# Attention and routed experts on one core: the value-times-output matrix from three half-precision products in quarter tiles of the array, and gathers that skip empty slots

## The chip, the core and the metric

The kernel runs on one core of one Trainium2 chip. The metric is the device time of one launch in microseconds (us), the median of three runs. The engines are TensorE (PE in the rows, its weight loads PEld), VectorE (DVE), ScalarE (ACT), GpSimd (POOL) and SyncE (SP), which here only issues DMAs.

## What is computed

For 16 batches of 1024 tokens of width 512: layer norm, cross attention of 8 heads of 64 to a context of 64 rows, a residual sum, a second layer norm, and then a shared two-layer network plus a mixture of 32 experts, of which each token takes 4. An expert holds at most 512 tokens.

```python
x = x + xattn(layernorm(x), ctx, Wq, Wk, Wv, Wo, bo)
# xattn: softmax(q k' / 8) v, heads side by side, @ Wo + bo
X = layernorm(x)
scores = sigmoid(X @ gate_w.T);  idx = top_k(scores + bias, 4)
w = scores[idx] / sum(scores[idx])
# slots in token order, C = 512 to an expert; what does not fit is dropped
h = silu(xe @ W1[e]) * (xe @ W3[e]);  ye = h @ W2[e]
out = sum(w * ye) + shared_ffn(X);  x = x + out
```

## The kernel before

**Token stage.** The tokens go through in 128 tiles of 128. One loop of steps, written out for each engine, staggers the work: in step n the scores of tile n-8, the softmax of the same tile, the mix of tile n-10, the second layer norm of tile n-13 and so on. The order on an engine is the order of the code. Two steps in four (called up steps here, n mod 4 = 1 and 2) carry the upward half of the shared network (L523), the other two (down steps, n mod 4 = 3 and 0) its downward half (L533). PE runs scores (L481), mix (L496), router (L513), network, and one piece of preparation.

Preparation folds weights into the context of a batch, so that attention needs two products to a tile: A = Wq K' of 512x512 (chunks 0 to 3 of a batch, L577), and M = V Wo (chunks 4 to 7, L585), one chunk in each step n = 8b + 1 + j of batch b. A chunk j is written by PE in step n (`prep_chunk`), and read in step n+1 by ACT, which rounds it (`a_h` L751, `m_h` L755), and by DVE, which keeps the rest (`a_l`, `m_l` L1222). Chunk 4+p of M is one f32 product of a 128x128 matrix `vbd` (V of the two heads of pair p in the two diagonal blocks, zeros elsewhere) with the 128x512 slice p of `wo_sb`; chunk 4 adds the bias `bo` through `head0` (L588). All of it goes through one bank of PSUM, `PREP_ps`.

K and V come for two batches at once (`kv`, L562, into the same bank): K in step 16bp - 1 and V in step 16bp + 3 of pair bp, read by ACT at L798 into `kbd` and `vbd`. From the largest V and Wo a power of two is found: `v_bound` (DVE, step 16bp+4), a sum over the partitions on PE (`bound_sum`) and `scales` (DVE, both step 16bp+5). It scales M when it is read out of PSUM.

The probabilities are split in two f16 parts (`p_h` ACT, `p_l` DVE L1254), turned by two DMA transposes (`turn_probabilities`, SP, L398, to `pt_h` and `pt_l`), and mixed in the next step. On SP they stand behind the store and the two transposes of a normalized tile (L383, L391), which wait for ACT's `x` (L822).

**Expert stage.** The router files each token's number into `slot_table`; slots that nobody takes keep numbers of 512 extra rows behind the tokens. For expert e, POOL gathers its 512 rows with four indirect DMAs (`gather`, L1507, ring of 6), PE turns them and runs both halves of the network (L1570, L1544, L1584), DVE weighs the result into `ye` (L1693, ring of 4), and POOL adds it to `out` with four more indirect DMAs (`scatter`, L1519). In a step POOL issues scatter(n-5) and then gather(n). A scatter waits until the one before it has landed (`added`).

Of the kernel before, what the change touches and what calls it, by code (L numbers as in the profile page):

```python
# [99 lines left out]
def kv_job(n):  # L100

    for bp in range(PAIRB):
        for q in range(2):
            if n == max(16 * bp - 1, 0) + 4 * q:
                return bp, q
    return None, None


def bound_job(n):

    for bp in range(PAIRB):
        if n == max(16 * bp - 1, 0) + 4 + (bp > 0):
            return bp
    return None
# [19 lines left out]
def tokens_and_experts(nc, x, xT, ctxT, wqT, wk, wv, wo, bo, gateT, bias, w1, w3, w2, sw1T, sw3T, sw2T, out, x2aug, table):  # L134
    stack = ExitStack()
    with stack:
# [14 lines left out]
        wo_sb = sb("wo_sb", [P, PAIRS, D], F32)  # L151
        kbd = sb("kbd", [P, 2, PAIRS, P], F32)
        vbd = sb("vbd", [P, 2, PAIRS, P], F32)
# [43 lines left out]
        wo_max = sb("wo_max", [P, 1], F32)  # L197
        bo_max = sb("bo_max", [P, 1], F32)
# [30 lines left out]
        S_ps, O_ps, BOUND_ps = [pb("S_ps0"), pb("S_ps1")], pb("O_ps"), pb("BOUND_ps")  # L229
# [9 lines left out]
        head_set, mean_set, wq_ready, bo_hi_set, bo_ready = sem("head_set"), sem("mean_set"), sem("wq_ready"), sem("bo_hi_set"), sem("bo_ready")  # L239
# [6 lines left out]
        mean_q = xr[:, 13, 0:PAIRS]  # L246

# [46 lines left out]
        def prep_bank(b, j):  # L294
            if b:
                return PREP_ps
            return (PREP_ps, U_ps, G_ps, O_ps, U_ps, G_ps, O_ps, U_ps)[j]
# [35 lines left out]
        with nc.Block() as block:  # L333
            @block.sync
            def _(sp):
# [4 lines left out]
                def load_tokens(g, k):  # L340
# [5 lines left out]
                    if g == 3 and k == 0:  # L346
                        sp.wait_ge(bo_ready, 1)
                        sp.wait_ge(wq_ready, PAIRS)
# [7 lines left out]
                def set_up():  # L356
# [7 lines left out]
                    sp.dma_start(wo_sb[:, :, :], wo.rearrange("(c p) d -> p c d", p=P)).then_inc(wo_loaded, 16)  # L364
# [12 lines left out]
                    sp.wait_ge(zero_set, 4)  # L377
# [90 lines left out]
            def _(pe):  # L468
# [97 lines left out]
                def prep_chunk(b, j):  # L566

                    bank = prep_bank(b, j)
                    evicted = b * 8 + j if b else (0 if j < KD else j - 2)
                    after(pe, prep_hi, evicted)  # L570
                    after(pe, prep_lo, evicted)
                    pe.wait_ge(kv_read, kv_jobs_until(b * 8 + j + 1) if b or j != KD - 1 else 1)
                    if j < KD:
                        if b == 0 and j == 0:
                            pe.wait_ge(wq_ready, PAIRS)
                        for p in range(PAIRS):
                            last = pe.matmul(bank[:, p * P:(p + 1) * P], wqc[:, p, j * P:(j + 1) * P],  # L577
                                             kbd[:, b % 2, p, :], start=True, stop=True)
                    else:
                        p = j - KD  # L580
                        if b == 0 and p == 0:
                            pe.wait_ge(wo_loaded, 16)
                            pe.wait_ge(bo_ready, 1)
                            pe.wait_ge(head_set, 2)
# [1178 lines left out]
```

## Time and profile before

| | |
|---|---|
| median of 3 runs | 1815.99 us (1815.87 to 1816.35) |
| profiled execution, its own time | 1819.74 us |
| its span | 1817.9 us |
| PE / DVE / ACT / POOL busy, share of the span | 91% / 77% / 59% / 69% |
| token stage (steady part) | about 100 to 1200 us, 16 steps in 156 us |
| passage from tokens to experts | about 1200 to 1366 us |
| expert stage | 1366 us to the end, 12.8 us to an expert |
| slots filled / all slots | 6,900 / 16,384 (the reference's router on its inputs) |
| empty slots of experts 6 to 31 | 7,948 of 13,312 |

The profile is of one execution. A row of a timeline has the start and the duration in us, the engine, the line, the operation and what it writes from what; in brackets stands the idle time of the engine before it and what ended it. A matmul's duration includes its way through the array, so the next one starts before it ends: the distance of the starts is what it costs. An f32 matmul is shown as two records.

### The profile page before, as it was taken

What the parts mean: (1) busy time and instruction counts of PE and PEld (TensorE: products, weight loads), DVE (VectorE), ACT (ScalarE), POOL (GpSimd) and SP (SyncE); (2) the same over time, 40 slices, a digit from 0 to 9 for tenths busy, and PEclk for the clock granted to TensorE, in tenths of its full rate; (3) what the DMA queues carried; (4) which work ended last, traced back from release to release, by engine and by line L of the source; (5) the groups of instructions that cost most, each with busy time, mean ns of one, the idle gap of its engine ahead of it and who ended that gap; (6) DMA issues with size and microseconds to landing.
All of it is one profiled execution on the core that took longest, in us unless ns stands there. A gap on an engine that the chain in (4) does not pass through costs nothing.

```text
span 1817.9 us, 31703 instructions
## 1 busy us (share of the span) xinstructions
PE 1654.4 (91%) x8928; PEld 1037.0 (57%) x8928; DVE 1390.9 (77%) x3486; ACT 1073.4 (59%) x2376; POOL 1257.8 (69%) x1105
## 2 busy tenths in 40 slices
PE   6999999999999999999999999997518999999991
PEld 5566666666566666666666566664304555555550
DVE  5679978978997897899789789997505777777771
ACT  5777767767777677677677677764203444444440
POOL 2337777766777777777777777777473787777864
PEclk8999999999999999999999999999759999999996
DMA  7657856666776666677566666666557999999885
GB/s 248 150 130 185 181 151 165 162 158 155 183 177 160 157 169 154 173 175 177 150 150 172 161 172 162 174 155 136 144 168 193 221 234 219 236 211 192 171 137 71
DMA packets 474531, 311.00 MB, mean 171 GB/s; under 512 B 338672, under 2 KB 381426, under 8 KB 474356
## 3 DMA queue, kind: packets, MB, share of 16 engines
q1 hardware_dynamic: 429300, 239.03, 51.2%
q0 software_dynamic: 45056, 69.93, 20.6%
q8 instruction: 73, 1.20, 0.3%
q14 instruction: 102, 0.84, 0.2%
HBM read 135.06 MB, written 110.17 MB: 135 GB/s over the span
## 4 chain that ended last, share of the span: by engine, by line
PE 45%; issue 20%; DVE 14%; ACT 7%; POOL 6%; DMA 3%; another core or an unknown queue 2%; SPq 1%; DVEq 0%; ACTq 0%; POOLq 0%
PE S_ps L481 10%; PE O_ps L496 9%; PE G_ps L523 4%; PE U_ps L523 4%; POOL out L1519 3%; PE GE_ps L1544 3%; PE UE_ps L1544 3%; POOL rows L1507 2%; PE YE_ps L1584 2%; PE PREP_ps L577 2%; DMA out<-ye,idx_far 2%; PE PREP_ps L562 2%; DVE top_s L1240 2%; DVE x_l L1190 1%
## 5 line engine op out<-in xcount | busy, mean ns | idle before, releaser
L897 POOL DMA_INDIRECT slot_table<-tok_line,slot x480 | 510.1, 1063 | 131.8 <-issue 128.0
L906 POOL TENSOR_TENSOR xt_l<-xt,xt_h 128x512 fp32r<-128x512 f32 x128 | 166.2, 1298 | 172.9 <-ACT xt_h L744 172.9
L781 ACT ACTIVATE prob<-S_ps,rs 128x512 f32<-128x512 f32 x128 | 88.0, 688 | 260.5 <-DVE S_ps L1246 157.2
L481 PE MATMUL S_ps<-a_h,xt_h 128*128 128x512 f32 x512 | 222.1, 434 | 0.6 <-DVE m_l L1222 0.6
L496 PE MATMUL O_ps<-m_h,pt_h 128*128 128x512 f16 x512 | 196.2, 383 | 7.7 <-DMA pt_l<-p_l 5.9
L481 PE MATMUL S_ps<-a_h,xt_l 128*128 128x512 f32 x512 | 200.7, 392 | 0.0
L481 PE MATMUL S_ps<-a_l,xt_h 128*128 128x512 f32 x512 | 200.6, 392 | 0.0
L496 PE MATMUL O_ps<-m_l,pt_h 128*128 128x512 f16 x512 | 194.8, 380 | 0.0
L496 PE MATMUL O_ps<-m_h,pt_l 128*128 128x512 f16 x512 | 194.7, 380 | 0.0
L921 POOL TENSOR_TENSOR prob<-prob,rsum 128x512 f32<-128x512 f32 x128 | 135.7, 1060 | 80.6 <-DVE rsum L1277 67.1
L1519 POOL DMA_INDIRECT out<-ye,idx_far x80 | 126.0, 1575 | 50.8 <-issue 31.3
L1636 ACT ACTIVATE xe_h<-TE_ps 128x512 f16<-128x512 f32 x128 | 75.7, 593 | 99.5 <-PE TE_ps L1570 39.3
L1682 DVE TENSOR_TENSOR xe_l<-TE_ps,xe_h 128x512 f16<-128x512 f32 x128 | 87.7, 687 | 47.3 <-issue 40.1
L481 PEld LDWEIGHTS S_ps<-a_h,xt_h 128*128 128x128 f32 x512 | 97.0, 189 | 30.0 <-issue 11.4
L1190 DVE TENSOR_TENSOR x_l<-x,x_h 128x512 f16<-128x512 f32 x126 | 89.7, 712 | 31.1 <-ACT x_h L832 22.7
L1584 PE MATMUL YE_ps<-down_w,he_h 128*128 128x512 f32 x256 | 110.8, 433 | 0.6 <-DVE he_l L1676 0.6
L481 PEld LDWEIGHTS S_ps<-a_l,xt_h 128*128 128x128 f32 x512 | 96.8, 189 | 24.4 <-issue 7.7
L1618 ACT ACTIVATE the<-GE_ps 128x512 f32<-128x512 f32 x64 | 38.2, 597 | 120.5 <-PE GE_ps L1544 88.4
L481 PEld LDWEIGHTS S_ps<-a_h,xt_l 128*128 128x128 f32 x512 | 96.4, 188 | 21.4
L1519 POOL DMA_INDIRECT out<-ye,idx_near x48 | 76.4, 1592 | 42.4 <-DVE ye L1693 26.7
L1570 PE MATMUL TE_ps<-ident_r,rows 128*128 128x128 f32 x512 | 67.0, 256 | 42.2 <-DVE xe_l L1682 33.8
L1693 DVE TENSOR_SCALAR ye<-YE_ps,rows 128x512 f32<-128x512 f32 x128 | 95.3, 745 | 10.8 <-PE YE_ps L1584 7.3
(242 smaller groups left out, 4800.8 us busy)
## 6 DMA issues: line engine op xcount, KB each, us to landing
xt<-in_xT SPq DMA_DIRECT2D x128, 256.0 KB
xr<-in_x SPq DMA_DIRECT2D x64, 512.0 KB, 3.8
x2aug<-x SPq DMA_DIRECT2D x128, 256.0 KB
out<-xr SPq DMA_DIRECT2D x64, 512.0 KB, 3.1
up_more<-in_w SPq DMA_DIRECT2D x36, 256.0 KB
slot_table<-tok_line,slot POOLq DMA_INDIRECT x512
up_w<-in_w SPq DMA_DIRECT2D x28, 256.0 KB
down_more<-in_w SPq DMA_DIRECT2D x18, 256.0 KB
```

What stands on the lines that cost most here:

```text
L481: last = pe.matmul(S_ps[t % 2][:, :], left[:, kc, :], right[:, b % 2, kc, :], start=(m == 0), stop=(m == 3 * KD - 1))
L496: last = pe.matmul(O_ps[:, :], left[:, t % 2, p, :], right[:, b % 2, p, :], start=(m == 0), stop=(m == 3 * PAIRS - 1))
L523: last = pe.matmul(bank[:, :], up_sb[:, kc, w0 + c * P:w0 + (c + 1) * P], part[:, g % 2, kc, :], start=(m == 0), stop=(m == 2 * KD - 1))
L781: act.activation(prob[:, t % 2, :, :], S_ps[t % 2][:, :].rearrange("p (h j) -> p h j", h=H), ACT.Exp, scale=rs[:, q % 2, 0, t % 2:t % 2 + ...
L897: pool.indirect_dma_start(table, bass.IndirectOffsetOnAxis(ap=slot[:, g % 2, i, q:q + 1], axis=0), tok_line[:, g % 2, i, :], None, bounds_ ...
L906: pool.tensor_tensor(xt_l[:, t % 2, :, :], xt[:, t % 2, :, :], xt_h[:, t % 2, :, :].bitcast(F32), ALU.subtract).then_inc(xt_lo, 1)
L921: pool.tensor_tensor(prob[:, t % 2, :, :], prob[:, t % 2, :, :], rsum[:, :].unsqueeze(2).to_broadcast([P, H, SKV]), ALU.mult).then_inc(pro ...
L1190: dve.tensor_tensor(split_rows(t)[1][:, :], x2[:, t % 2, :], split_rows(t)[0][:, :], ALU.subtract).then_inc(x2_lo, 1)
L1519: pool.indirect_dma_start(out, bass.IndirectOffsetOnAxis(ap=index(e, c), axis=0), ye[:, e % 4, c, :], None, bounds_check=TOKENS + PAD - 1, ...
L1544: last = pe.matmul(bank[:, :], up_set(e)[:, kc, w0 + c * P:w0 + (c + 1) * P], part[:, e % TURNED, kc, :], start=(n == 0), stop=(n == 2 * K ...
L1584: last = pe.matmul(YE_ps[i % 2][:, :], part[:, e % 2, c, i * P:(i + 1) * P], down_w[:, e % 2, c, :], start=(n == 0), stop=(n == 2 * KI - 1))
L1693: dve.tensor_scalar(ye[:, e % 4, i, :], YE_ps[i % 2][:, :], w, None, ALU.mult).then_inc(y_read, 1)
```

## The change

1. **M.** `vbd` is gone. V is kept without zeros in `v_raw` and split, already scaled, in two f16 parts `v_h` (ACT) and `v_l` (DVE); Wo is scaled by a power of two and split once into `wo_h` and `wo_l`. A pair of chunks is now made in one step from twelve f16 products of 64x64 by 64x512: three products (`v_h wo_h`, `v_l wo_h`, `v_h wo_l`) of each of four heads, where even heads lie in partitions 0 to 63 and odd ones in 64 to 127, and the two pairs go to output partitions 0 to 63 and 64 to 127. Even heads write `PREP_ps`, odd ones a second bank `ODD_ps` (which was `BOUND_ps`). Steps 8b+5 and 8b+7 carry two chunks, 8b+6 and 8b+8 none. A's columns are written in the order even heads, odd heads, to match.
2. **Reading M.** The scale is in already, so `m_h` is a plain copy and `m_l` a plain subtraction.
3. **Order.** V comes in step 16bp+1 instead of 16bp+3 (first pair: 2 for 4), `v_bound` in 16bp+2 instead of 16bp+4 (first pair: 3 for 4), `bound_sum` and `scales` in the step after it, the split of V in the step after that. `scales` has a sixth step, `v_scale`.
4. **Setup.** Wo is loaded into memory that `x2t_h` uses later. Its power of two and its two parts are made at the start (ACT 128x2048 and DVE 128x2048).
5. **Gathers.** From the 7th expert on the bounds check is 512 lower, so an empty slot moves no row; what the ring held there is computed with and added to rows that are cut off.

```diff
 def kv_job(n):
-            if n == max(16 * bp - 1, 0) + 4 * q:
+            if n == max(16 * bp - 1, 0) + 2 * q:
 def bound_job(n):
-        if n == max(16 * bp - 1, 0) + 4 + (bp > 0):
+        if n == 16 * bp + 2 + (bp == 0):
...
 def prep_chunk(b, j):
+                    if j in (KD + 1, KD + 3):
+                        return
...
-                        last = pe.matmul(bank[:, :], vbd[:, b % 2, p, :], wo_sb[:, p, :], start=True, stop=(p > 0))
+                    if j == KD:
+                        pe.wait_ge(v_split, b // 2 * 2 + 4)
+                        pe.wait_ge(head_set, b // 2 + 3)
+                    for k, (left, right) in enumerate(((v_h, wo_h), (v_l, wo_h), (v_h, wo_l))):
+                        for half in range(2):
+                            pair = (j - KD) + half
+                            rows = slice(half * SKV, (half + 1) * SKV)
+                            for odd in range(2):
+                                c = slice(odd * DH, (odd + 1) * DH)
+                                last = pe.matmul(prep_bank(b, j + odd)[rows, :], left[c, b % 2, pair, :], right[c, pair, :],
+                                                 start=(k == 0), stop=(k == 2 and (odd > 0 or j > KD)))
...
 act, step:
-                            act.wait_ge(scale_step, b // 2 * 5 + 4)
-                            act.activation(m_h[:, b % 2, j - KD, :], prep_bank(b, j)[:, :], ACT.Identity,
-                                           scale=m_scale[:, b // 2 % 2:b // 2 % 2 + 1]).then_inc(prep_hi, 1)
+                            act.activation(m_h[:, b % 2, m_chunk(j), :], prep_bank(b, j)[:, :], ACT.Copy).then_inc(prep_hi, 1)
+                    bp = bound_job(n - 2)
+                    if bp is not None:
+                        if bp == 0:
+                            act.wait_ge(maxima, 5)
+                            act.activation(wo_h[:, :, :], wo_raw, ACT.Identity, scale=wo_power[:, 1:2]).then_inc(v_split, 1)
+                        act.wait_ge(scale_step, bp * 6 + 6)
+                        after(act, prep_done, bp * 16)
+                        act.activation(v_h[:, :, :, :], v_raw[:, :, :, :], ACT.Identity, scale=v_scale[:, :]).then_inc(v_split, 1)
...
+                def v_low(bp):
+                    if bp == 0:
+                        dve.wait_ge(v_split, 1)
+                        dve.scalar_tensor_tensor(wo_l[:, :, :], wo_raw, wo_power[:, 1:2], wo_h[:, :, :], ALU.mult,
+                                                 ALU.subtract).then_inc(v_split, 1)
+                        dve.wait_ge(head_set, 2)
+                    after(dve, prep_done, bp * 16)
+                    dve.wait_ge(scale_step, bp * 6 + 4)
+                    for r in (0, 32):
+                        last = dve.tensor_scalar(head0[r:r + 1, 0:DH], ones_f[r:r + 1, 0:DH], m_scale[r:r + 1, bp % 2:bp % 2 + 1],
+                                                 None, ALU.mult)
+                    last.then_inc(head_set, 1)
+                    dve.wait_ge(v_split, bp * 2 + 3)
+                    dve.scalar_tensor_tensor(v_l[:, :, :, :], v_raw[:, :, :, :], v_scale[:, :], v_h[:, :, :, :], ALU.mult,
+                                             ALU.subtract).then_inc(v_split, 1)
...
 def gather(e):
-                    bounds_check=TOKENS + PAD - 1, oob_is_err=False).then_inc(landed, 16)
+                    bounds_check=(TOKENS if e >= RING else TOKENS + PAD) - 1, oob_is_err=False).then_inc(landed, 16)
```

PE at the end of an up step 8b+5, where the first part of M is made. Before:

```order
L523 MATMUL U_ps<-x2t_l,up_sb 128x512
L585 MATMUL PREP_ps<-wo_sb,vbd 128x512
L588 MATMUL PREP_ps<-bo_parts,head 128x512
L481 MATMUL S_ps<-a_h,xt_h 128x512
```

The same place in the changed kernel (`x2t_h` and `up_sb` belong to the shared network, `head` to the bias):

```order
L606 MATMUL PREP_ps<-wo_h,v_h 64x512
L606 MATMUL ODD_ps<-wo_h,v_h 64x512
L606 MATMUL PREP_ps<-wo_h,v_h 64x512
L606 MATMUL ODD_ps<-wo_h,v_h 64x512
L606 MATMUL PREP_ps<-wo_h,v_l 64x512
L606 MATMUL ODD_ps<-wo_h,v_l 64x512
L606 MATMUL PREP_ps<-wo_h,v_l 64x512
L606 MATMUL ODD_ps<-wo_h,v_l 64x512
...
L609 MATMUL PREP_ps<-bo_parts,head 128x512
L492 MATMUL S_ps<-a_h,xt_h 128x512
```

One f32 product of 128 columns has become twelve f16 ones of 64, which alternate between the two banks; they do the work of this step's chunk and the next one's.

ACT in step 16bp+4, before:

```order
L744 ACTIVATE xt_h<-xt 128x512
L751 ACTIVATE a_h<-PREP_ps 128x512
L822 ACTIVATE x<-xr,nb,rs 128x512
L832 ACTIVATE x_h<-x 128x512
```

and in the changed kernel:

```order
L767 ACTIVATE xt_h<-xt 128x512
L774 ACTIVATE a_h<-PREP_ps 128x512
L786 ACTIVATE v_h<-v_raw,v_scale 128x512
L854 ACTIVATE x<-xr,nb,rs 128x512
L864 ACTIVATE x_h<-x 128x512
```

The split of V stands ahead of `x`, for which SP's queue waits.

DVE at the start of the program (setup steps 5 and 6), in the changed kernel; before, neither `wo_l`, `head` nor `v_l` stood between `a_l<-O_ps` and the first `m_l`:

```order
L1275 TENSOR_TENSOR a_l<-O_ps,a_h 128x512
L1094 SCALAR_TENSOR_TENSOR wo_l<-x2t_h,wo_power,wo_h 128x2048
L1100 TENSOR_SCALAR head<-ones_f,m_scale 1x64 x2
L1104 SCALAR_TENSOR_TENSOR v_l<-v_raw,v_scale,v_h 128x512
L1033 TENSOR_SCALAR nt<-mv 128x4
L1278 TENSOR_TENSOR m_l<-U_ps,m_h 128x512
```

The first product of M waits for all of them.

## Rows read from the trace of the kernel before

**Rows 1.** By stretch: us, busy of PE, PEld, DVE, ACT, POOL, clock, DMA, GB/s.

```profile
572.00:728.00 156.00, 154.74 (x860) 98.48 (x859) 134.45 (x375) 110.83 (x261) 115.50 (x105) 1.00 0.66 166
1500.00:1600.00 100.00, 95.05 (x504) 58.18 (x503) 72.75 (x110) 44.34 (x72) 79.59 (x62) 1.00 1.03 222
1760.00:1780.00 20.00, 18.68 (x84) 11.24 (x82) 13.72 (x20) 6.04 (x9) 11.01 (x7) 1.00 0.60 75
```

**Rows 2.** Waits: who waited for whom, total us, times, longest us.

```profile
PE PREP_ps L585 <- ACT kbd L798: 7.7, 7, 1.4
PE O_ps L496 <- DMA pt_l<-p_l: 5.9, 5, 2.0
PE PREP_ps L577 <- ACT vbd L798: 2.0, 2, 1.4
ACT kbd L798 <- remote: 18.3, 5, 3.7
```

**Rows 3.** Timeline of POOL: start, us, line; first issues of scatters 1, 19, 21, 22, 28.

```profile
1403.55 1.62 POOL L1519 DMA_INDIRECT out<-ye,idx_near  x1 [0.39 <-issue]
...
1644.41 1.62 POOL L1519 DMA_INDIRECT out<-ye,idx_far  x1 [1.61 <-DMA out<-ye,idx_far]
...
1671.31 1.62 POOL L1519 DMA_INDIRECT out<-ye,idx_far  x1 [0.30 <-issue]
...
1684.17 1.62 POOL L1519 DMA_INDIRECT out<-ye,idx_far  x1 [0.30 <-issue]
...
1762.31 1.54 POOL L1519 DMA_INDIRECT out<-ye,idx_far  x1 [5.39 <-issue]
```

**Rows 4.** Timeline of PE around two products of M, up steps 8b+5 and 8b+6.

```profile
772.93 0.38 PE L523 MATMUL U_ps<-x2t_l,up_sb 128*128 128x512 f16 x1
773.15 1.02 PE L585 MATMUL PREP_ps<-wo_sb,vbd 128*128 128x512 f32 x2
774.10 0.50 PE L588 MATMUL PREP_ps<-bo_parts,head 64*128 64x512 f32 x1
774.53 0.50 PE L481 MATMUL S_ps<-a_h,xt_h 128*128 128x512 f32 x1
...
783.64 1.02 PE L585 MATMUL PREP_ps<-wo_sb,vbd 128*128 128x512 f32 x2
784.49 0.22 PE L544 MATMUL R_ps<-member,earlier 128*128 128x128 bf16 x1
```

**Rows 5.** Timeline: SP's second transpose, and the mix that waits for it.

```profile
723.77 1.27 SPq L398 DMA_TRANSPOSE pt_l<-p_l  x1
726.96 0.39 PE L496 MATMUL O_ps<-m_h,pt_h 128*128 128x512 f16 x1
...
800.66 1.27 SPq L398 DMA_TRANSPOSE pt_l<-p_l  x1
804.48 0.39 PE L496 MATMUL O_ps<-m_h,pt_h 128*128 128x512 f16 x1
```

**Rows 6.** Chain of waits around 880 us: start, us, what.

```profile
879.98 3.44 DMA pt_l<-p_l
```

**Rows 7.** Groups by line and form: xcount, busy us, mean ns, idle before.

```profile
L1624 ACT ACTIVATE down_w<-down_more 128x1024 fp32r<-128x1024 bf16 x18 | 18.9, 1049 | 0.0
L1507 POOL DMA_INDIRECT rows<-x2aug,idx_far x80 | 83.6, 1045 | 24.4 <-issue 24.4
L897 POOL DMA_INDIRECT slot_table<-tok_line,slot x480 | 510.1, 1063 | 131.8 <-issue 128.0
```

**Rows 8.** Timeline of the start: DVE, PE and ACT.

```profile
21.50 2.28 DVE L1021 TENSOR_REDUCE wo_max<-wo_sb 128x1 f32<-128x2048 f32 x1
25.64 2.05 PE L585 MATMUL U_ps<-wo_sb,vbd 128*128 128x512 f32 x2
28.45 0.69 ACT L755 ACTIVATE m_h<-U_ps,m_scale 128x512 f16<-128x512 f32 x1 [1.26 <-PE U_ps L588]
32.74 0.47 PE L481 MATMUL S_ps<-a_h,xt_h 128*128 128x512 f32 x1 [0.62 <-DVE m_l L1222]
```

More of the change, by code:

```diff
@@ L150, in tokens_and_experts @@
         wqc = sb("wqc", [P, PAIRS, D], F32)
-        wo_sb = sb("wo_sb", [P, PAIRS, D], F32)
+        wo_h = sb("wo_h", [P, PAIRS, D], F16)
+        wo_l = sb("wo_l", [P, PAIRS, D], F16)
         kbd = sb("kbd", [P, 2, PAIRS, P], F32)
-        vbd = sb("vbd", [P, 2, PAIRS, P], F32)
+        v_raw = sb("v_raw", [P, 2, PAIRS, SKV], F32)
+        v_h = sb("v_h", [P, 2, PAIRS, SKV], F16)
+        v_l = sb("v_l", [P, 2, PAIRS, SKV], F16)
         wk_sb = sb("wk_sb", [P, KC, H * DH], F32)
@@ L295, in prep_bank, with m_chunk @@
             if b:
[L296 to L297 removed]
+                return ODD_ps if j in (KD + 1, KD + 3) else PREP_ps
+            return (PREP_ps, U_ps, G_ps, O_ps, U_ps, G_ps, O_ps, ODD_ps)[j]
+        def m_chunk(j):
+            return (0, 2, 1, 3)[j - KD]
         def x_pair(g, k):
@@ L573, in prep_chunk @@
                     if j < KD:
                         if b == 0 and j == 0:
-                            pe.wait_ge(wq_ready, PAIRS)
+                            pe.wait_ge(wq_ready, PAIRS + 2)
                         for p in range(PAIRS):
[L577 to L584, printed above, removed]
-                        last = pe.matmul(bank[:, :], vbd[:, b % 2, p, :], wo_sb[:, p, :], start=True, stop=(p > 0))
-                        if p == 0:
-                            last = pe.matmul(bank[:, :], head0[:, :], bo_parts[:, :], start=False, stop=True)
@@ L589, in prep_chunk @@
-                    last.then_inc(prep_done, 1)
+                            last = pe.matmul(bank[:, :].rearrange("d (r q j) -> d r q j", r=2, q=PAIRS)[:, :, p, :],
+                                             wqc[:, p, j * P:(j + 1) * P],
+                                             kbd[:, b % 2, p, :].rearrange("c (r j) -> c r j", r=2), start=True, stop=True)
+                        last.then_inc(prep_done, 1)
+                        return
+                    if b == 0 and j == KD:
+                        pe.wait_ge(bo_ready, 1)
@@ L591, in bound_sum @@
+                    if j == KD:
+                        last = pe.matmul(bank[:, :], head0[:, :], bo_parts[:, :], start=False, stop=True)
+                    last.then_inc(prep_done, 2)
                 def bound_sum(bp):
@@ L789, in step @@
                         if bp == 0:
[L790 removed]
+                            act.wait_ge(zero_set, 2)
                         act.wait_ge(kv_done, bp * 2 + q + 1)
                         after(act, prep_done, bp * 16 - (4 if q == 0 else 0))
[L793 to L799 removed]
+                        if q == 1 and bp:
+                            act.wait_ge(v_split, bp * 2 + 2)
+                        if q == 0:
+                            for h in range(2):
+                                r = slice(h * DH, (h + 1) * DH)
+                                last = act.activation(kbd[r, :, :, h * SKV:(h + 1) * SKV],
+                                                      kv_ps[r].rearrange("p q b j -> p b q j"), ACT.Copy, scale=DH ** -0.5)
+                        else:
+                            last = act.activation(v_raw[:, :, :, :], kv_ps.rearrange("p q b j -> p b q j"), ACT.Copy)
                         last.then_inc(kv_read, 1)
```

75 lines of the change are left out of this document (41 added, 34 removed).

## The prediction

> **What bounds the kernel now.** I first read the busy times by stretch. In the steady token stage PE is busy 154.7 of 156 us and DVE, the next, 134.5 [rows 1]. The list of waits says the same from the other side: what PE waits for there is short. It stands seven times for ACT's reading of K (7.7 us in all), five times for the turned probabilities (5.9) and twice for the reading of V (2.0) [rows 2]. So a microsecond taken from PE counts, until one of these waits grows. In the expert stage PE is busy 95 of 100 us, and the DMA share is 1.03 [rows 1], yet PE is not what ends the kernel: POOL's adds to `out` run an expert and more behind it. A scatter starts when its issues are due and when the one before has landed. From scatter 1 at 1403.55 to scatter 28 at 1762.31 there are 27 intervals of 13.29 us; the undisturbed ones are 12.86 (1671.31 to 1684.17), and some have a wait in them for the landing (1.61 at scatter 19) [rows 3]. The end therefore hangs on two sums, one for each stage, and the passage between them, where the change does nothing.
>
> **The change part by part, as terms against the profiled execution** (its own time is 3.75 us over the median; I carry the difference over to the median unchanged).
>
> **1. M on PE.** A plain chunk costs 783.64 to 784.49, 0.86 us with rounding. The one with the bias costs 773.15 to 774.53, 1.38, where 0.86 and one pass of 512 columns (772.93 to 773.15, 0.22) would be 1.08: 0.30 more, for a product with 64 rows among those with 128 [rows 4]. A batch has three plain chunks and one with the bias: 3.96 us. Afterwards it has two groups of twelve f16 products. No row shows two products in different quarters of the array. The bounds are three passes for a group, if the four of a round run together (3 x 0.216 = 0.65), and twelve passes (2.59), if they take turns. I take the low end, since the four of a round use different rows or different columns and never the same part of a bank, and add 0.30 to each group for the change of shape: 0.95, and with the bias 0.95 + 0.22 + 0.30 = 1.47. A batch then costs 2.42, that is 1.54 less. The first batch is part of the setup; for 15 batches the term is **-23.1**. Without any price for the shape it would be 15 x (3.96 - 1.52) = -36.6.
>
> The row of the bias product is what speaks against the low end, by its 0.30 us. The Trainium skill says why (TensorEngine Tiling (Array Packing), Key Properties): changing the tiling mode drains TensorE; and its Restrictions say that column tiling disables the fast weight load. It also gives packing short of the ideal (TensorE: Matmul & The Clock Gate, Part 3: four tiles 3.07 times as fast as one). With that factor a group would take an estimated 12 x 0.216 / 3.07 = 0.84 instead of 0.65, and the sum would be 5.7 us less good. No row here shows it.
>
> **2. What the mixes give back.** A mix needs `pt_l`, whose transpose SP issues; ACT, DVE and SP reach that point at their own pace. I compared issue and mix over the steady stage. The distance is 3.82 us in step 16bp+9 and 3.19 in 16bp+1 [rows 5], and 3.5 to 8 in most others. PE stood for it once for 3.44 [rows 6]; with 3.19, which comes back in six of the seven pairs, it didn't stand. So the landing takes less than 3.2 as a rule; I take 2.8, and 2.5 to 3.2 as its ends. In front of the mix of step 9 PE would come 1.54 earlier, but only 3.82 - 2.8 = 1.0 is free: 0.5 is given back. The saving of the second batch falls around the K job. What is saved before it is kept, because there ACT waits for PE (18.3 us in 5 waits) [rows 2]; the 0.8 behind it (step 16's product is gone) meets a mix with 0.4 free, so 0.4 is given back. Together 0.9 for a pair of batches, times 7: **+6.3**. If the landing takes 3.2, nearly 10; if 2.5, about 2.
>
> **3. The V job and the split.** V read in an up step has 3.5 us of network products (16 of 0.22) between it and the next product into the bank, so the 2.0 us of waits for it go [rows 2]. `v_h` (128x512, about half of the 1.05 us of an activation twice as wide [rows 7]) stands ahead of `x` in step 16bp+4, on which SP and the mix of step 5 hang, and `v_bound` and `scales` move to steps 2 and 3 on DVE, ahead of the reciprocals. V's own reading is one activation instead of two, which pays for `v_h` in sum but in another place. I take 0.5 us of standing for a pair, 7 x 0.5 - 2.0 = **+1.5**; between -2 and +6. The plain copy and subtraction, the smaller reduction of V and the two rows of `head0` are hidden beside PE's work.
>
> **4. Setup.** Now the first product of M starts at 25.64, as soon as the scale is bounded, and its reading at 28.45 stands ahead of the first scores at 32.74 [rows 8]. Afterwards it waits for `wo_h`, about 2 us (twice a 128x1024 activation of 1.05 [rows 7]), for `wo_l`, about 2.3 (as the 2.28 of `wo_max`, equally wide [rows 8]), and for `v_l` 0.7: 5 us in a row, of which about 1 comes back because V and `wo_max` start earlier. **+3.7**, between +1 and +6. It isn't hidden later, as PE sets the pace from there.
>
> **5. Gathers.** POOL's price for an issue does not fall: a filing of slots, whose rows are mostly out of bounds, costs 1.06 us and a gather 1.05 [rows 7]. What falls is the traffic, by 7,948 rows of about 33,000 gathered and scattered, in a stretch with DMA share 1.03. It can give back the standing of the scatter chain, at most 27 x (13.29 - 12.86) = 11.6 us. At the end, without gathers and with a share of 0.60 [rows 1], a scatter lands in 5.39 [rows 3], less than the four gather issues that cover it. But much of the standing lies around scatter 19, where the gathers are of full experts and stay. I take half: **-5.5**, between -1 and -11.6.
>
> **Sum:** -23.1 + 6.3 + 1.5 + 3.7 - 5.5 = -17.1; 1816.0 - 17.1 = 1799.
>
> **Rivals.** *a) The quarters take turns.* A group costs 2.59 + 0.30, a batch 5.78 + 0.52 = 6.3, 2.34 more than now: +35; nothing is given back at the mixes, the V job gains 1, setup costs 5, gathers give 5.5: 1850. The place is the end of steps 8b+5 and 8b+7 on PE. It decides from a group of 1.73 us on: there 30 x (1.73 - 0.95) = 23.4 has eaten the term. For it: no row shows such products together, and the one product of another shape already cost 0.30 [rows 4]. Against: different partitions and banks. *b) Half of it:* two of the four at a time, as those that share their rows could come one after the other: six passes, 1.30 + 0.30 = 1.60 for a group, 3.72 for a batch, 0.24 less than now; 3.6 us saved in all, nothing given back: 1816 - 3.6 + 1.5 + 3.7 - 5.5 = 1812. *c) The turned probabilities set the pace.* If ACT, DVE and SP leave no room at all, only the saving in front of the K job is kept, 7 x 0.76 = 5.3: 1816 - 5.3 + 1.5 + 3.7 - 5.5 = 1810. For it: DVE is busy 86% with ACT's work between its own, and the landing of 3.44 [rows 6]. Against: the six of 3.19 [rows 5]. *d) Everything gives:* -23.1 + 2 + 1.5 + 3.7 - 11.6 = -27.5, 1788.5, and 1781 with half of the price of shapes gone. That fewer rows move than the text says can't be: the counts come from the reference's own router.
>
> **How the numbers follow.** Forecast, 1791 to 1807: 0.53. d) 0.16, b) 0.12, c) 0.08, a) 0.08, slower by another way such as a much longer setup 0.03. Faster than 1812.4 by over 0.2%, which is about what a measurement of this kernel can tell from no change: forecast, d), c) and about half of b), 0.84; within 0.2%: 0.06; slower: 0.10. For 8 in 10 the range takes in b) and c) above and most of d) below: 1783 to 1813.
>
> **What would show it.** Right: the twelve products of a group start within about 0.7 us and the next scores 0.3 later; 16 steps take some 2 us less than 156; more standing of PE at the mix for `pt_l`, 10 to 15 us in all; first scores at about 36.5; expert steps on PE still 12.8, scatter intervals nearer to 12.86. Wrong: starts 0.2 us apart in a group (a, b); standing for `pt_l` over 20 us (c); scores or `scales` waiting for ACT or DVE in steps 2 to 4; scatter intervals as now.

## The result, and the profile after

The changed kernel takes 1803.48 us in the median of 5 runs (1800.86 to 1811.64), beside 1815.87 (1812.50 to 1816.35) for the kernel before: a ratio of 0.9955, 95% interval 0.9933 to 0.9977, 8 us by the ratio. A second measurement on another chip gave 0.9957 [0.9934, 0.9980]. It is faster, at 0.45% instead of the 0.94% forecast. The profiled execution took 1803.48 us, with a span of 1801.7. Two single executions of 5557 us (before_p_first) and 6133 us (the kernel before in the same job), three times as long as all others, are in none of the ratios below.

The busy times by stretch (the columns of [rows 1]; the last stretch is again the time just ahead of the last scatter):

```profile
572.00:728.00 156.00, 154.21 (x903) 98.54 (x903) 137.46 (x388) 112.00 (x266) 117.99 (x106) 1.00 0.72 168
1500.00:1600.00 100.00, 95.05 (x502) 57.93 (x501) 72.59 (x111) 42.89 (x71) 81.16 (x61) 1.00 0.98 203
1746.00:1764.00 18.00, 17.38 (x89) 10.37 (x88) 12.57 (x20) 6.85 (x12) 10.98 (x8) 1.00 0.67 85
```

The steady stage looks as in [rows 1], only DVE has more to do in the same time: more steps fit in. How many is told by the mixes. From the seventh mix (mix 6) to the 119th (mix 118) there are seven pairs of batches, 112 steps. Timelines of PE, the first product of each, before and then after:

```profile
93.17 0.39 PE L496 MATMUL O_ps<-m_h,pt_h 128*128 128x512 f16 x1
...
1185.63 0.39 PE L496 MATMUL O_ps<-m_h,pt_h 128*128 128x512 f16 x1
```

```profile
108.12 0.39 PE L507 MATMUL O_ps<-m_h,pt_h 128*128 128x512 f16 x1
...
1182.08 0.39 PE L507 MATMUL O_ps<-m_h,pt_h 128*128 128x512 f16 x1 [0.80 <-DMA pt_l<-p_l]
```

The seven pairs went from 1092.46 to 1073.96 us, but mix 6 comes 14.95 later: most of the steady stage's 18.5 is paid back ahead of it. A group of M (PE, an up step; the twelve products and what follows, for [rows 4]):

```profile
697.88 0.40 PE L606 MATMUL PREP_ps<-wo_h,v_h 64*64 64x512 f16 x1
697.89 0.40 PE L606 MATMUL ODD_ps<-wo_h,v_h 64*64 64x512 f16 x1
...
698.12 0.38 PE L606 MATMUL PREP_ps<-wo_h,v_l 64*64 64x512 f16 x1
...
698.66 0.50 PE L609 MATMUL PREP_ps<-bo_parts,head 64*128 64x512 f32 x1
699.09 0.50 PE L492 MATMUL S_ps<-a_h,xt_h 128*128 128x512 f32 x1
```

The four of a round start within 0.01 us of each other, rounds are 0.24 and 0.22 apart, and from the first product to the bias product it is 697.88 to 698.66, 0.78 (0.77 in the group without it). That is not the whole price, as the products next to a group start later too. It is seen from the last product of the network to the second of the scores, here in a down step with a group and in one with nothing between them, and then in a down step of the kernel before with a plain chunk:

```profile
718.67 0.39 PE L544 MATMUL U_ps<-down_sb,ht_l 128*128 128x512 f32 x1
718.99 0.40 PE L606 MATMUL PREP_ps<-wo_h,v_h 64*64 64x512 f16 x1
...
719.76 0.50 PE L492 MATMUL S_ps<-a_h,xt_h 128*128 128x512 f32 x1
720.10 0.39 PE L492 MATMUL S_ps<-a_l,xt_h 128*128 128x512 f32 x1
...
727.10 0.39 PE L544 MATMUL U_ps<-down_sb,ht_l 128*128 128x512 f32 x1
...
727.55 0.39 PE L492 MATMUL S_ps<-a_l,xt_h 128*128 128x512 f32 x1
```

```profile
792.26 0.39 PE L533 MATMUL U_ps<-down_sb,ht_l 128*128 128x512 f32 x1
792.49 1.02 PE L585 MATMUL PREP_ps<-wo_sb,vbd 128*128 128x512 f32 x2
792.95 0.80 PE L481 MATMUL S_ps<-a_h,xt_h 128*128 128x512 f32 x1
793.59 0.40 PE L481 MATMUL S_ps<-a_l,xt_h 128*128 128x512 f32 x1
```

The way is 1.43 with a group, 0.45 with nothing and 1.33 with a plain chunk (1.32 in the median), so that a group costs 0.98 and a plain chunk 0.87 (0.86 in an up step). With the bias the way is 1.84 instead of 1.93 before, a price of 1.39 instead of 1.48. A batch costs 0.98 + 1.39 = 2.37 instead of 1.48 + 0.86 + 2 x 0.87 = 4.08, which is 1.71 less. What PE waits for between 50 and 1260 us, beside [rows 2]:

```profile
PE O_ps L507 <- DMA pt_l<-p_l: 19.7, 23, 2.5
PE PREP_ps L590 <- ACT m_h L777: 3.6, 1, 3.6
PE PREP_ps L606 <- ACT kbd L828: 1.4, 1, 1.4
```

The mixes stand 23 times for `pt_l` instead of 5 times; the waits for V's reading are gone, and those for K's are 1.4 instead of 7.7. In five other kernels with the same order in the steady stage the first of these waits adds up to 20.9 to 23.5. The waits for K went because ACT reads K sooner. In one pair, before and then after:

```profile
708.89 2.92 PE L562 MATMUL PREP_ps<-ctx_sb,wk_sb 128*128 128x128 f32 x24
...
713.56 1.19 ACT L798 ACTIVATE kbd<-PREP_ps 64x512 f32<-64x512 f32 x2 [3.66 <-remote]
...
714.90 1.10 PE L585 MATMUL PREP_ps<-wo_sb,vbd 128*128 128x512 f32 x2 [1.26 <-ACT kbd L798]
```

```profile
714.29 2.92 PE L573 MATMUL PREP_ps<-ctx_sb,wk_sb 128*128 128x128 f32 x24
...
717.25 1.20 ACT L828 ACTIVATE kbd<-PREP_ps 64x512 f32<-64x512 f32 x2 [1.21 <-PE PREP_ps L573]
```

ACT starts 4.67 us after K's first product before, and 2.96 after the change, at once when K is there; so it is in the other pairs of the steady stage (3.9 to 4.7 before, 3.0 after). What held ACT back before isn't shown: the profile calls it "remote". The start (DVE, PE and ACT by time, beside [rows 8]):

```profile
17.87 4.85 PE L573 MATMUL PREP_ps<-ctx_sb,wv_sb 128*128 128x128 f32 x24 [1.50 <-DVE a_l L1275]
24.89 2.27 DVE L1052 TENSOR_REDUCE wo_max<-x2t_h 128x1 f32<-128x2048 f32 x1
28.72 0.52 PE L619 MATMUL ODD_ps<-bound,ones_f 128*128 128x1 f32 x2 [4.21 <-DVE bound L1067]
29.10 2.05 PE L590 MATMUL O_ps<-kbd,wqc 128*128 128x128 f32 x8
31.69 1.99 ACT L783 ACTIVATE wo_h<-x2t_h,wo_power 128x2048 f16<-128x2048 f32 x1
33.72 2.35 DVE L1094 SCALAR_TENSOR_TENSOR wo_l<-x2t_h,wo_power,wo_h 128x2048 f16<-128x2048 f32 x1 [1.20 <-ACT wo_h L783]
36.51 0.75 DVE L1104 SCALAR_TENSOR_TENSOR v_l<-v_raw,v_scale,v_h 128x512 f16<-128x512 f32 x1
37.52 0.60 PE L606 MATMUL U_ps<-wo_h,v_h 64*64 64x512 f16 x1 [6.36 <-DVE v_l L1104]
43.97 0.77 PE L492 MATMUL S_ps<-a_h,xt_h 128*128 128x512 f32 x1 [2.81 <-POOL xt_l L938]
```

and in the kernel before V's product and the third chunk of A behind it:

```profile
19.48 2.84 PE L562 MATMUL PREP_ps<-ctx_sb,wv_sb 128*128 128x128 f32 x24
22.16 1.06 PE L577 MATMUL O_ps<-kbd,wqc 128*128 128x128 f32 x8
```

M's first product comes at 37.52 instead of 25.64, the first scores at 43.97 instead of 32.74. PE stands 4.2 and then 6.4 us in a row. V's product starts 1.6 us earlier than before and ends later: it takes 4.85 us instead of 2.84, with a granted clock of 0.50 from 18 to 20 us and 0.52 from 20 to 22, where the kernel before had 1.00 from 20 to 24. The experts' scatters, beside [rows 3] (POOL, first issues of scatter 1 and 28):

```profile
1396.12 1.62 POOL L1576 DMA_INDIRECT out<-ye,idx_near  x1 [0.30 <-issue]
...
1746.17 1.54 POOL L1576 DMA_INDIRECT out<-ye,idx_far  x1 [5.70 <-issue]
```

350.05 us for 27 intervals instead of 358.76. The two profiles thus differ by +15.0 up to mix 6, -18.5 over the seven pairs, -1.5 for the nine mixes after them, -2.4 in the passage and -8.7 in the chain of scatters: -16.1, by which scatter 28 starts earlier. That is twice what the ratio of the runs shows, and the experiments tell why: much of the -8.7 is a matter of which execution was profiled, and the -2.4 may be too.

### The profile page after: what moved, and what is told of

It is laid out like the page before. It is cut to its first block, busy times and chain, and to the rows that moved or that the text cites. A ratio compares the mean times of both kernels' runs of the same rounds, so it can differ in the third digit from the quotient of the medians.

```text
span 1801.7 us, 32252 instructions
## 1 busy us (share of the span) xinstructions
PE 1635.8 (91%) x9184; PEld 1027.0 (57%) x9184; DVE 1396.7 (78%) x3520; ACT 1066.7 (59%) x2377; POOL 1257.6 (70%) x1104
## 3 DMA queue, kind: packets, MB, share of 16 engines
q0 software_dynamic: 45056, 52.67, 18.5%
## 4 chain that ended last, share of the span: by engine, by line
PE 48%; DVE 17%; issue 14%; ACT 7%; SPq 3%; DMA 3%; another core or an unknown queue 3%; POOL 2%; DVEq 0%; ACTq 0%; POOLq 0%
PE O_ps L507 9%; PE S_ps L492 8%; PE GE_ps L1601 5%; PE UE_ps L1601 5%; PE YE_ps L1641 4%; PE G_ps L534 3%; PE PREP_ps L573 3%; PE U_ps L534 3%; SPq L402 2%; DMA pt_l<-p_l 2%; DVE top_s L1298 2%; DVE x_l L1246 2%; PE PREP_ps L590 2%; POOL out L1576 1%
## 5 line engine op out<-in xcount | busy, mean ns | idle before, releaser
L507 PE MATMUL O_ps<-m_h,pt_h 128*128 128x512 f16 x512 | 197.5, 386 | 21.3 <-DMA pt_l<-p_l 19.7
L492 PE MATMUL S_ps<-a_h,xt_h 128*128 128x512 f32 x512 | 212.4, 415 | 2.8 <-POOL xt_l L938 2.8
L507 PEld LDWEIGHTS O_ps<-m_h,pt_h 128*128 128x128 f16 x512 | 50.2, 98 | 106.2 <-DMA pt_l<-p_l 33.6
L1721 DVE SCALAR_TENSOR_TENSOR gte<-the,GE_ps 128x512 f32<-128x512 f32 x64 | 44.0, 688 | 83.3 <-ACT the L1675 67.7
```

Of the source, the lines that this page charges most:

```text
L492: last = pe.matmul(S_ps[t % 2][:, :], left[:, kc, :], right[:, b % 2, kc, :], start=(m == 0), stop=(m == 3 * KD - 1))
L507: last = pe.matmul(O_ps[:, :], left[:, t % 2, p, :], right[:, b % 2, p, :], start=(m == 0), stop=(m == 3 * PAIRS - 1))
```

## The experiments

Each kernel was timed against the kernel before in the same job. The three columns from the trace are of one execution each.

| kernel | ratio to before | first scores | mix 6 to 118 | scatter 1 to 28 |
|---|---|---|---|---|
| before | 1 | 32.74 | 1092.46 | 358.76 |
| changed | 0.9955 [0.9933, 0.9977] | 43.97 | 1073.96 | 350.05 |
| after_again | 0.9957 [0.9934, 0.9980] | 44.21 | 1076.30 | 351.49 |
| rows_all | 0.9981 [0.9959, 1.0004] | 43.75 | 1077.27 | 349.93 |
| before_skip | 0.9978 [0.9959, 0.9997] | 31.86 | 1090.97 | 351.58 |
| setup_a_first | 0.9916 [0.9891, 0.9940] | 39.03 | 1075.68 | 353.73 |
| setup_fast | 0.9916 [0.9886, 0.9947] | 34.87 | 1074.98 | 359.04 |
| turns | 0.9961 [0.9939, 0.9984] | 43.59 | 1074.75 | 357.55 |
| third | 0.9928 [0.9905, 0.9951] | 42.66 | 1073.38 | 350.00 |
| p_first | 0.9894 [0.9868, 0.9920] | 43.43 | 1062.51 | 350.01 |
| before_p_first | 0.9936 [0.9911, 0.9960] | 29.98 | 1086.04 | 351.64 |
| third_p_first | 0.9860 [0.9835, 0.9885] | 42.52 | 1060.41 | 352.09 |
| vh_late | 0.9994 [0.9971, 1.0016] | 43.52 | 1082.09 | 352.62 |
| vl_late | 0.9986 [0.9966, 1.0006] | 43.84 | 1082.26 | 349.65 |
| both_fixes | 0.9836 [0.9804, 0.9868] | 34.35 | 1063.23 | 350.54 |
| both_fixes_all_rows | 0.9866 [0.9836, 0.9895] | 35.33 | 1064.53 | 357.82 |

The seven pairs repeat well: the six kernels whose steady stage is the changed kernel's lie between 1073.96 and 1077.27, mean 1075.5, and the two with that of before at 1092.46 and 1090.97. So a difference of 5 us in that column speaks, and one of 2 does not. The chain of scatters comes in two kinds, 350 to 354 and 357 to 359.

### The same kernel again

> The changed kernel once more, unaltered, as the base that its variants in the same job are compared with, and to see whether its times scatter again over 11 us (1800.9 to 1811.6, where the kernel before stays within 4). Theory (the scatter is a matter of the chip's state in those runs): 1801 to 1806 in all rounds. Rival (the new kernel has a place where two orders of arrival are possible, such as the landing of the turned probabilities just when PE comes for them): again runs 5 us and more apart.

Twelve runs lay between 1805.7 and 1816.2, 10.5 us apart as before; but the kernel before, in 29 runs of the same job, lay between 1806.2 and 1829.0. So the theory's range is passed, and the rival's spread is there, but not for the rival's reason: the kernel before has none of the changed places and spreads more. The scatter isn't a trait of the changed kernel, and the first few runs of before had only looked steady. The traces show where executions differ: in the chain of scatters (350 or 358 us) and in the passage from the last mix to scatter 1, which took between 133.3 and 139.9 us in these kernels without regard to the edit.

### The gathers

> The changed kernel, but the gathers fetch the rows of empty slots again in every expert. Theory (the skipped rows shorten the chain of scatters, 358.8 to 350.1 us in the two traces): 6 to 9 us slower than the changed kernel. Rival (the scatter chain is shorter because the experts start at another time against the transfers): within 3 us of it. The token stage and the setup are the same in both.

```
-                    bounds_check=(TOKENS if e >= RING else TOKENS + PAD) - 1
+                    bounds_check=TOKENS + PAD - 1
```

The ratio rose by 0.24%, 4.4 us, with intervals that overlap. The trace contradicts the theory's reason: with all rows fetched the chain took 349.93 us, no more than with them skipped.

> The kernel before with one part of the change: gathers from the 7th expert on skip empty slots. Theory (the part is worth 4 us, as in rows_all): 0.9978 of before, between 0.997 and 0.9985. Rival (it is worth nothing; the other parts made all of the gain): 1.000. The forecast's term of 5.5 us would be 0.997.

> The kernel of both repairs, but the gathers fetch the rows of empty slots again. Theory (the skipped rows are worth what the run rows_all lost, 4 us): 3 to 6 us slower than both_fixes. Rival (the chain of scatters takes 350 or 358 us by chance, as in the runs setup_fast and turns, whatever is gathered): no difference over 2 us in the medians.

Three pairs of kernels differ in this line alone, and the ratios agree: 0.24%, 0.22% and 0.30%, 4.0 to 5.4 us. The medians of the same runs lie further apart, 7.0, 4.8 and 8.3 us. Only before_skip's interval leaves out no difference by itself; it is the agreement of the three that speaks. One trace would not have shown it. Of the four kernels that fetch all rows, two have the long chain (before and both_fixes_all_rows); of the twelve that skip them, also two (setup_fast and turns). In the long ones two or three of the intervals between scatters 13 and 20 are over 14 us, as here in setup_fast (POOL, first issues of two neighbouring ones):

```profile
1575.54 1.62 POOL L1593 DMA_INDIRECT out<-ye,idx_far  x1 [1.93 <-DMA out<-ye,idx_far]
...
1590.32 1.62 POOL L1593 DMA_INDIRECT out<-ye,idx_far  x1 [2.06 <-issue]
```

What decides between the two kinds is open, and with it whether the skipped rows make the long one rarer or each interval a little shorter.

### The setup

> The changed kernel, but for the first pair of batches V's network product stands at step 4 again, behind three chunks of A, and the split of wo and V at step 6, ahead of the reading of M's first chunk. Theory (the forecast's +3.7 us for the setup held for the two splits; the rest of the +11.2 at the first scores comes from V's product, its bound and the sum of the bounds standing ahead of A's chunks): first scores at about 36.5 instead of 43.97, 7 us faster in all. Rival (the splits themselves and TensorE's lower clock while it waits for them make it): first scores at 41 or later, under 3 us faster.

```
-            if n == max(16 * bp - 1, 0) + 2 * q:
+            if n == max(16 * bp - 1, 0) + (2 if bp else 4) * q:
...
-        if n == 16 * bp + 2 + (bp == 0):
+        if n == 16 * bp + 2 + 2 * (bp == 0):
...
+                    if n == 6:
+                        split_high(0)
```

First scores at 39.03: 4.9 of the 7.5 us expected, and 0.41% in time. V's product ahead of A cost most of these 5 us; the edit also moves the splits, and the two were not tried apart. In the changed kernel V's product stood in PE's queue in front of A's second chunk, so that DVE came to the maximum of wo at 24.89 instead of 21.50 before (21.60 here), and A's last chunk stood behind the sum of the bounds (29.10 instead of 22.16 before and 22.70 here), with `wo_h` on ACT behind its reading. The clock has a part in it: V's product takes 2.84 us here instead of 4.85, and A's last chunk 1.06 instead of 2.05. The waits of PE between 20 and 45 us show what remains:

```profile
PE U_ps L606 <- DVE v_l L1109: 6.8, 1, 6.8
PE S_ps L492 <- POOL xt_l L943: 2.8, 1, 2.8
```

> The changed kernel with A's chunks ahead of V again in the first pair, as in the run setup_a_first, and besides wo split in halves, the high halves on ACT ahead of the sums of x, v_l ahead of the row of m_scale, so that M's first group waits for half of wo only. Theory (the 6.8 us in which PE stands between the sum of the bounds and M's first group are the chain wo_h 2.0, wo_l 2.35, head 0.5, v_l 0.7, and the lower clock follows from that standing): M's first group at about 29.3 instead of 37.5 (32.6 with A first), first scores at 36, 8 to 10 us faster than the changed kernel. Rival (the first scores wait for the reading of M and the split of x^T in any case): first scores at 39, no more than setup_a_first brought (about 5).

```
+                        for q in (0, 2):
+                            act.activation(wo_h[:, q:q + 2, :], wo_raw[:, q:q + 2, :], ACT.Identity,
+                                           scale=wo_power[:, 1:2]).then_inc(bo_hi_set, 1)
...
+                    if n == 5:
+                        split_high(0)
```

```profile
28.42 0.60 PE L607 MATMUL U_ps<-wo_h,v_h 64*64 64x512 f16 x1 [3.24 <-DVE v_l L1110]
34.87 0.77 PE L492 MATMUL S_ps<-a_h,xt_h 128*128 128x512 f32 x1 [2.81 <-POOL xt_l L947]
```

M's first group starts at 28.42 and the first scores at 34.87, 9.1 earlier than in the changed kernel: the chain of splits made 4.2 of it, and 2.1 remain to the 32.74 of before. In time it brought no more than setup_a_first (0.9916 both); its profile fell on a long chain of scatters. Beside p_first, where the same edit makes both_fixes, it is worth 0.58%. I take 7 to 11 us. PE's clock shows in the same place: after the standing, the first ten products of the scores start 0.43 apart, at 1.2 GHz (granted clock 0.50 from 34 to 38 us), where a steady one takes 0.23, some 2 us in all; in the changed kernel it is the first twelve. Before, they started 0.23 apart at once.

### What a group costs, and what a cheaper one brings

> The changed kernel with the twelve products of a group in another order: the three of one quarter of the array follow each other, instead of the four quarters in turn. Theory (the quarters work side by side only because neighbours in the order go to different quarters): starts 0.22 us apart within a quarter, a group takes 2.6 to 2.7 us instead of 0.77, and with what the mixes now stand taken off the kernel is 40 to 55 us slower. Rival (PE overlaps quarters whatever the order): group 0.77 as now, no difference.

```
-                    for k, (left, right) in enumerate(((v_h, wo_h), (v_l, wo_h), (v_h, wo_l))):
-                        for half in range(2):
+                    for half in range(2):
...
+                            for k, (left, right) in enumerate(((v_h, wo_h), (v_l, wo_h), (v_h, wo_l))):
```

```profile
696.70 0.40 PE L606 MATMUL PREP_ps<-wo_h,v_h 64*64 64x512 f16 x1
696.71 0.40 PE L606 MATMUL ODD_ps<-wo_h,v_h 64*64 64x512 f16 x1
696.72 0.40 PE L606 MATMUL PREP_ps<-wo_h,v_h 64*64 64x512 f16 x1
696.73 0.40 PE L606 MATMUL ODD_ps<-wo_h,v_h 64*64 64x512 f16 x1
696.94 0.38 PE L606 MATMUL PREP_ps<-wo_h,v_l 64*64 64x512 f16 x1
...
697.49 0.50 PE L609 MATMUL PREP_ps<-bo_parts,head 64*128 64x512 f32 x1
```

My theory failed clean. In the program the first quarter's product with v_l is second and the second quarter's first is fourth; on PE the fourth starts at 696.71 and the second at 696.94. Each quarter works off its own products, whatever their order, and the group takes 0.79 (1.45 instead of 1.43 by the longer way). The kernel's time did not change. This agrees with one rule of the Trainium skill (TensorEngine Tiling (Array Packing), Key Properties): different tiles work independently. It disagrees with another (TensorE: Matmul & The Clock Gate, Part 3, The mechanism), that matmuls start and end strictly in program order.

> The changed kernel with four of the twelve products of each group of M: the products with v_l and with wo_l are left out, so that M has the high parts alone; all splits are still made. PE loses 30 times 0.43 us, 12.9 us. Theory (at about half of the mixes PE already stands for the turned probabilities): 4 to 8 us faster. Rival a (PE alone sets the pace): 12 to 13 us faster. Rival b (the turned probabilities alone set it): under 2 us.

```
-                    for k, (left, right) in enumerate(((v_h, wo_h), (v_l, wo_h), (v_h, wo_l))):
+                    for left, right in ((v_h, wo_h),):
```

The group fell from 0.77 to 0.34, and PE had 28 times 0.43 = 12.0 us less to do between mix 6 and mix 118. Only 2.1 arrived (1075.5 to 1073.4), hardly more than the scatter of that column. In time it is 0.29%, 5 us, which fits the theory's 4 to 8; but another 2.2 of it lie ahead of mix 6 (104.83, where four kernels with the same setup have 107.05 on the mean), in the setup and not in the stage that the theory is about. For the steady stage the trace decides for rival b: with the old order of splits, making M cheaper than now on PE brings next to nothing.

### What caps it

> The changed kernel, but in every step ACT, DVE and SP take the split and the transposes of the probabilities ahead of those of x2's rows. Theory (PE now stands for pt_l at 20 to 40 mixes, 20 to 50 us in all; x2's turned rows are needed only 2.6 us later than pt_l, so the order is the wrong one): pt_l is issued about 2.6 us earlier, the standing at the mix goes, 16 steps take 151 to 152.5 us instead of 153.7, 8 to 16 us faster in all. Rival (the three engines have no time left in a step, and what is no longer waited for at the mix is waited for at the logits behind it or at the next scores): within 3 us.

```
+                    t = at(n, MIX)
+                    if t is not None:
+                        turn_probabilities(t)
                     t = at(n, X2)
                     if t is not None:
                         store_rows(t)
                         turn_rows(t)
```

(with the same exchange of the two splits on ACT and on DVE.) The waits of PE between 50 and 1260 us:

```profile
PE R_ps L521 <- DMA x2t_l<-x_l: 6.4, 2, 5.8
PE G_ps L541 <- issue: 5.0, 9, 2.0
PE O_ps L504 <- DVE xr L1251: 3.8, 2, 2.1
```

No mix stands for `pt_l` any more, and the seven pairs take 1062.51 instead of 1075.5. The time is as the theory has it, 11 us less than the changed kernel.

> The kernel before with the probabilities ahead of x2's rows on ACT, DVE and SP, and nothing of the change. Theory (before the change PE stood for pt_l little, 6 to 11 us, so that the old order cost little there, and cost much only once M was cheap): 3 to 7 us faster than before (0.9975), so that the step from here to p_first, with the change, is 14 us or more. Rival (the order is worth its 12 us in any case, and the change's own saving is given back elsewhere): 10 to 12 us faster (0.994).

Here trace and time part. In time the order brought 0.64% (7 to 16 us by the interval), as much as with the change, which is the rival's value. In the trace it brought 5.7 us between mix 6 and mix 118 (1091.7 to 1086.0) and 12.1 with the change (1075.5 to 1063.4, the mean of the three kernels with this stage). I rest on the trace, which compares the stretch in question and repeats within 3 us, but the time doesn't bear it out, and the price of the old order before the change stays open between 6 and 12. In four of the seven pairs of before nothing is gained at all (156.20 and 156.43, 156.31 and 156.36, 156.20 and 156.25, 152.30 and 152.15 in the two orders), because PE sets them.

> p_first with four of the twelve products of a group (the products with v_l and wo_l left out, M has the high parts alone). With the old order the same cut took 12.0 us of work from PE between mix 6 and mix 118 and brought 2.1 us there. Theory (with the probabilities first PE sets the pace again): 9 to 12 us less there than p_first's 1062.5 to 1064.5, so 1051 to 1055; about 0.983 of before. Rival (another chain through ACT, DVE and SP, the one over the scores, caps it as well): 1058 or more.

The rival holds: 1060.41, only 3.0 less than 1063.4, and not 9 to 12. Step 16bp+9 grew from 9.9 to between 10.4 and 11.0 us in six pairs of seven, and step 16bp+7, 8.4 to 9.3 us in p_first, takes 9.0 to 9.4 in six. PE now waits for the rows of x2 and for the sum of x and O:

```profile
PE R_ps L521 <- DMA x2t_l<-x_l: 10.4, 9, 6.0
PE O_ps L504 <- DVE xr L1251: 4.7, 7, 1.7
```

So there is a floor at 1060.4 / 7 = 151.5 us for a pair, set by the other engines, as there was one at 1073.4 / 7 = 153.3 in the old order; a pair of the kernel before takes 156.0. Which of the chains through DVE sets it wasn't tried.

### The places of v_h and v_l

> The changed kernel, but for pairs 1 to 7 v_h stands behind the exponentials of step 16bp+4 on ACT, and v_l behind the reciprocal of the sums on DVE, instead of ahead of the rows of x2 and the split of the probabilities. Theory (v_h's 0.6 us delays the turned probabilities of that step, and the mix behind it stands for them): step 16bp+4 takes 8.4 us instead of 9.0, 3 to 5 us faster in all. Rival (the probabilities are late there for other reasons, or the next step takes the gain back): within 1 us.

> The changed kernel with v_h in its place, but v_l of pairs 1 to 7 behind the reciprocal of the sums on DVE. With both moved, the seven pairs took 1082.1 us instead of 1075.5. Theory (v_h in its old place fills a stretch in which ACT waits for the scores anyway, and behind it there is none): v_l alone costs nothing or gains a little, 1072 to 1076. Rival (v_l in front of the residuals on DVE is what delays): again 1080 or more.

```
-                    bp = bound_job(n - 2)
-                    if bp is not None:
-                        v_low(bp)
...
+                    bp = bound_job(n - 2)
+                    if bp:
+                        v_low(bp)
                     roots(n, NEWTON)
```

Both theories fell. Step 16bp+4 did come down to 8.33 us, as I had expected of vh_late, but step 16bp+7 took 9.0 to 11.2 instead of 8.4 to 9.4, and the seven pairs took 6.6 us more. vl_late, with v_h in its old place, takes as long (1082.26): v_l behind the reciprocal of the sums, in front of the residuals, is what costs, and with v_l there v_h's place is worth nothing measurable (v_h late and v_l early can't be had, since v_l needs v_h). The standing at the mix of step 16bp+5 that I had read as v_h's price was time that the next steps had to wait for in any case.

### Both repairs

> The changed kernel with both repairs: the setup of setup_fast (A first, halves of wo) and the probabilities ahead of x2's rows of p_first. Theory (the two act in different stretches and add up: -9 at the first scores, -11 to -12 in the steady stage): first scores at 35, last mix at about 1239, 1.4 to 1.8% faster than the kernel before. Rival (a gain of the setup is taken back by the first steps, as the two setup runs gave no more than 0.4% of it): the same as p_first, 1.06% faster.

1786.42 us in the median beside 1818.19, 0.9836 [0.9804, 0.9868]: 1.6% faster than the kernel before, where the repairs alone are 0.8% and 1.1% faster. First scores at 34.35, mix 127 at 1239.15 (before 1267.69, changed 1262.63). The two repairs add up.

## Why the forecast was half right

The sign, the mechanism and the median (1803.5, inside 1783 to 1813) came as forecast; the size did not: by the ratio 8 us instead of 17. By the prediction's own steps:

**1. M on PE, -23.1: right.** A group costs 0.98 where the term has 0.95, with the bias 1.39 instead of 1.47, a batch 2.37 instead of 2.42. The low end was the right one: the three rounds take 0.69, and 0.29 around them go with the change of shape, where I had taken 0.30. Only the price before was a little low (4.08 instead of 3.96, as the bias product also makes the next one late), so that the saving is 15 x 1.71 = -25.6. With the Trainium skill's factor for packing (TensorE: Matmul & The Clock Gate, Part 3) the twelve products alone would be an estimated 0.84; the 0.69 of the trace is below that. Rivals a and b fall.

**2. Give-back at the mixes, +6.3, and 3. V job and split, +1.5: too small together, beside a saving that I had put at nothing.** Over the 14 batches between mix 6 and mix 118, PE lost 14 x 1.71 = 23.9 us of work. It also lost its waits for V (2.0 in this stretch) and for K (6.4), and the sum had only the first. I had read ACT's 18.3 us at `kbd` as waits for PE; the row says "remote", and K was there up to 1.8 us before ACT went on. Of these 32.3 us 16.2 arrived (1091.7 to 1075.5). 16.1 was given back, where the terms have 9.8 (6.3 and 3.5). I had priced the two mixes with the least room one by one. What failed is that picture: the other engines have a floor of their own over 16 steps, 153.3 us, and the changed kernel is within 0.3 of it (third). That is rival c, which I had at 0.08. It was wrong only in where the floor lies: I put it 0.76 us a pair below before, and it lies 2.6 below.

**4. Setup, +3.7: this is the step that failed.** It is +11.2 at the first scores, beyond the bound of +6, and about +14.3 at mix 6 (107.05 in four kernels with this setup, 92.7 in two with that of before). The splits were priced well (1.99, 2.35, 0.75). The sum had "about 1 comes back because V and `wo_max` start earlier". `wo_max` starts 3.4 us later, and V's product starts 1.6 earlier but is read 0.4 later. It waits for A's first chunk to leave its bank, runs at half the clock, and then holds back A's second and third, and through them DVE and ACT (5 us, setup_a_first). I had read the table of jobs, and not what each queue has in front of the moved job. The rest is the chain of splits, in which M's first group waits for the whole of wo (4.2 us, setup_fast), and the clock at 1.2 GHz after it.

**5. Gathers, -5.5: right in size.** 4.0 to 5.4 us by the ratios of three pairs of kernels. The reading behind it, that the excess of the intervals over 12.86 can be halved, isn't shown: the 8.7 between the two profiles is mostly the difference of two kinds of execution.

**The sum, corrected:** +14.3 for the setup (in which batch 1's saving is already counted), -16.2 over the seven pairs, -1.1 behind them, -4.6 for the gathers: -7.6, beside 8 by the ratio. The forecast's -17.1 had the token stage right within 2 us (-15.3 instead of -17.3). That was luck: the waits for K that it left out (-6.4) and the give-back that it had too small (by 6.3) cancel. The setup was short by 11.

Of the signs named: the starts within 0.7 us came true, 16 steps came down by 2.3 on the mean against the 2 named, PE stands 19.7 us for `pt_l` (20.9 to 23.5 in the others) where 10 to 15 were named and over 20 was rival c's sign, and the scatters are mostly 12.83 to 12.88 apart. The first scores (36.5 named) were the one that was off.

## What to carry to other kernels

Before a job is moved ahead, list on every engine what is queued behind it and in front of it: a product moved up two steps here was read later than before, and what hangs on it later still, because it took the slot in front of the chunks that its own inputs and readers wait for. When an engine at 99% is relieved, ask how long the others need for the same stretch: relief below that floor is worth next to nothing (2.1 of 12.0 us here), while a new order on the waiting engines, with no work removed, brought 12 us where taking 24 us of M's work from PE brought 16. And measure what a product costs from a neighbour that stays to a neighbour that stays: here 0.2 of a group's 0.98 us lay outside its own rows. One profile of each kernel is two draws: where a stretch comes in two lengths, compare it over many, or trust the runs.

## What the runs showed of the hardware

- Four 64x64 products of f16 with 512 columns start within 0.01 to 0.03 us, and three rounds take 0.69 us, where one full-size product takes 0.22; with what the products around them lose, the group costs PE 0.98.
- Quarters of the array work off their products out of program order: with a quarter's three products in a row in the program, the group takes 0.79 (turns).
- An indirect gather's price on POOL doesn't fall with its rows (1.04 us, as in [rows 7]), and 7,948 rows less are worth 4 to 5 us here.
- After 6.4 us of standing, a stretch of M's products and 2.8 us more of standing, the scores' first twelve products run at 1.2 GHz (starts 0.43 apart, 5.2 us); with 3.2 and 2.8 us of standing (setup_fast) it is the first ten, 4.4 us.
- V's 24 products of 128 columns take 2.84 us at a granted clock of 1.00 (before), and 4.85 at 0.50 to 0.52 (changed).
- The same kernel's executions differ by up to 23 us (29 runs of before, 1806.2 to 1829.0), in the passage and the chain of scatters.
